# Sorted rows emptied by DMA step by step ahead of the scatters, in place of late padding; two tile tables, the first in pieces in the last group

## The chip, the cores and the metric

One NeuronCore of a Trainium2 chip runs the kernel. The metric is the device time of one execution in microseconds (us), the median of three runs. Below, PE is TensorE, DVE VectorE, ACT ScalarE, POOL GpSimd and SP SyncE.

## What is computed

64 sequences of 64 tokens with 128 features (4,096 tokens) go through cross attention with 16 heads of 64, and then through a layer of 8 experts of which each token uses one, that of the nearest centroid. In float32:

```python
x = x + xattn(layernorm(x), ctx, ctx)            # 16 heads, softmax(q k / 8) v, @ Wo
h = layernorm(x)                                 # the experts' layer works on this
xn = h * (scale * rsqrt(mean(h ** 2) + 1e-6))
ids = argmin(dist2(xn, centroids))               # 8 experts
a, g = split(xn @ up_w[e])                       # 2 x 256 wide
y = (a * silu(g)) @ down_w[e]                    # for e = ids of the token
x = x + (y + h)
```

## The kernel before

**Tiling.** Tokens go in 32 tiles of 128 (a step each), four steps to a group, 8 groups (`GROUPS`). The first seven groups run `group` on each engine, the last group (step s = 28 to 31) and the tail behind it are written out by hand. Each engine executes its own list in order, and semaphores join the lists: where an engine waits, all that is behind it on that engine waits too.

**A step of attention.** PE multiplies the `scores` of step s (L646), the projections of the next group (`unit`, L628, and `context_values`, L636), turns the probabilities of step s-1 (`turn_probs`, L659), multiplies them with the values (`attend`, L680) and projects step s-2 (`project`, L693). DVE subtracts the maximum (`less_top`, L1182 and L1183), ACT takes the exponential (L991), DVE sums it (`sum_up`, L1188 and L1189), and POOL multiplies by the inverse (`normalise`, L517). ACT copies what PE made out of PSUM (`attended_out`, L1000, first in each of its steps; `probs_out`, L995).

**Sorting by expert.** For each group of tokens, a group late: DVE measures the residual (`gather_x2`, `measure_x2`), POOL takes the roots (`root_x2`, L458) and normalises (`norm_x2`, `scaled`), PE turns the rows (`turn_normed`) and multiplies by the centroids (`dots`), DVE picks the expert (`add_norms`, `choose`, L1234 to L1251), PE counts ranks (`ranks`), DVE makes the row number (`places`, L1257 to L1263). POOL then writes the group's 512 rows into the table `sorted_rows` in HBM with four indirect DMAs (`scatter`, L536). The table has a region of 4,224 rows of 260 floats (1,040 bytes) for each expert, with no gaps between the rows of an expert.

**The experts' tail.** PE takes tiles of 128 sorted rows of one expert two at a time (pair q of 20, `FPAIRS`; 39 tiles, `FT`). SP reads each tile into one of 20 buffers (`rows_in`, L394). Then `turn_rows` (PE, L843), `rows_rounded` (ACT, L1090), `rows_rest` (DVE, L1393), `up` (PE, L876), `gates` (ACT, L1100), `gated_acts` (DVE, L1401), `turn_act` (PE, L865), `act_turned` (ACT, L1095), `down` (PE, L857), `results` (DVE, L1410, into one of `FO` = 8 buffers) and `store` (POOL, L586, indirect to the token's place in the output; rows that name no token are dropped). `down` of pair q-2 stands ahead of `up` of pair q.

**Which tile is whose.** A tile table says for each tile its expert (`t_experts`, read by PE) and first row (`t_row`, read by SP). DVE makes it from the counts (`counts` on PE, `take_counts`, `spread_tiles`, `name_tiles` on DVE), three times: for 12 tiles from the whole tiles of the first five groups (in the group before the last, steps 25 and 26), for 8 more from seven groups (at pair 3), and for the other 20 from all (at pair 6), `EARLY = (12, 20)`, `EARLY_GROUPS = (5, 7)`. Before the last 20 tiles are read, the rows behind each expert's last one must hold no token: `place_pads` (DVE) finds their place, and SP and ACT each write four tiles of `pad_row` there (L410, L1152), SP ahead of reading the last tiles.

Of the kernel before, what the change touches and what calls it, by code (L numbers as in the profile page):

```python
# [38 lines left out]
FO = 8  # L39
# [3 lines left out]
EARLY = (12, 20)  # L43
EARLY_GROUPS = (5, 7)
assert all(g * TPG - EXPERTS + 1 >= n for n, g in zip(EARLY, EARLY_GROUPS))
FPAIRS = (FT + 1) // 2
LATE = 2 * FPAIRS - EARLY[1]
# [14 lines left out]
def xattn_ffn(nc, x, ctx_t, wq, wk, wv, wo, scale, cent_t, up_w, down_w, out):  # L62
# [5 lines left out]
    with ExitStack() as es:  # L68
# [90 lines left out]
        count_i = sb("count_i", [P, EXPERTS], I32)  # L159
        ntile = sb("ntile", [P, EXPERTS])  # L160
        used = sb("used", [P, EXPERTS + 1])
        used_rows = sb("used_rows", [P, 1])
# [5 lines left out]
        pad_at = sb("pad_at", [P, EXPERTS])  # L168
        pad_i = sb("pad_i", [P, EXPERTS], I32)
        part_f = sb("part_f", [P, 1])  # L170
        pad_row = sb("pad_row", [P, ROW])
        tile_no = sb("tile_no", [P, LATE])
        tile_e = sb("tile_e", [P, LATE])
        tile_r = sb("tile_r", [P, LATE])
        pair_e = sb("pair_e", [P, FPAIRS + 4])
        four_e = sb("four_e", [P, FPAIRS + 2])
# [95 lines left out]
        pads_found = sem("pads_found")  # L272
        padded = sem("padded")
# [66 lines left out]
        def _(sp):  # L340
# [73 lines left out]
            for j in range(EARLY[1], FT):  # L414
                rows_in(j)
# [5 lines left out]
        def _(pool):  # L421
# [182 lines left out]
        def _(pe):  # L604
# [333 lines left out]
            for q in range(3, FPAIRS + 2):  # L938
# [11 lines left out]
                if q < FPAIRS:  # L950
                    turn_rows(q)
# [560 lines left out]
```

## Time and profile before

| | us |
|---|---|
| median of 3 runs | 443.94 (442.87 to 445.77) |
| the profiled execution, its time | 444.18 |
| its span (first to last instruction) | 442.3 |
| PE busy | 395.8 (89%) |
| DVE, ACT, POOL busy | 279.2, 244.8, 247.6 |

The profile is one execution. A span is cut into 40 slices of 11 us in the first view; the timeline gives instructions in order of time with the idle time before them and what ended it; a group of the same instructions in a row is one line. PEclk is TensorE's granted clock in tenths of full speed.

### The profile page before, as it was taken

Reading aid. Unit: us, or ns where it says so; the run is one execution under the profiler, and the core shown is the slowest. Engines: PE = TensorE matmul, PEld = TensorE weight load, DVE = VectorE, ACT = ScalarE, POOL = GpSimd, SP = SyncE. Lnnn points to the kernel's source line nnn. Section 1 sums busy time; section 2 is a strip of 40 time slices with the busy share of each in tenths; the row PEclk is TensorE's granted clock in tenths of the full one; section 3 lists DMA queues with packets and bytes.
Section 4 is the critical chain, followed back from the end, with each engine's and each line's share of the span. In section 5 each row is a group of like instructions: output and inputs, shape, how many; then the busy total and the mean of one; then the engine's idle time right before and its main releaser. Section 6 shows DMA issues by size and latency. Waiting matters only on the chain.

```text
span 442.3 us, 14598 instructions
## 1 busy us (share of the span) xinstructions
PE 395.8 (89%) x6017; PEld 328.1 (74%) x6017; DVE 279.2 (63%) x770; ACT 244.8 (55%) x516; POOL 247.6 (56%) x282
## 2 busy tenths in 40 slices
PE   8989999989998998999999999969997856689990
PEld 4667878878886887888788878848886645578870
DVE  3485576577756764876686588766774457735440
ACT  5647656656665665666646666535566423245540
POOL 4332326827665665568475747641556184667773
PEclk9999999999999999999999999988999998979996
DMA  8900101101111111120210001001910012646210
GB/s 265 322 27 25 50 3 50 48 26 51 51 49 50 40 36 50 50 74 12 64 50 27 27 2 52 1 25 25 326 40 1 2 62 56 197 135 163 66 36 3
DMA packets 23648, 29.21 MB, mean 66 GB/s; under 512 B 2803, under 2 KB 17653, under 8 KB 23456
## 3 DMA queue, kind: packets, MB, share of 16 engines
q1 hardware_dynamic: 19648, 21.00, 15.5%
q0 software_dynamic: 2832, 6.50, 4.2%
q8 instruction: 48, 0.79, 0.8%
q10 hardware_dynamic: 1104, 0.79, 0.6%
q14 instruction: 16, 0.13, 0.1%
HBM read 18.63 MB, written 10.11 MB: 65 GB/s over the span
## 4 chain that ended last, share of the span: by engine, by line
PE 61%; POOL 12%; DVE 10%; issue 9%; ACT 5%; DMA 1%; POOLq 0%
PE bank L628 18%; PE bank L693 11%; PE bank L636 10%; POOL out L586 8%; PE bank L680 7%; PE bank L646 7%; PE bank L659 5%; POOL spare_p L317 2%; DVE top L1182 2%; DVE soft L1183 2%; PE bank L709 1%; POOL sorted_rows L536 1%; DVE total L1188 1%; ACT turned L995 1%; ACT soft L991 1%
## 5 line engine op out<-in xcount | busy, mean ns | idle before, releaser
L517 POOL TENSOR_TENSOR soft<-soft,inv 128x1024 f32<-128x1024 f32 x32 | 60.9, 1903 | 95.1 <-DVE inv L1189 95.1
L982 ACT COPY qk<-bank 128x512 f32<-128x512 f32 x104 | 60.4, 583 | 35.4 <-PE bank L628 33.0
L693 PEld LDWEIGHTS bank<-wo_sb,attended 128*128 128x128 f32 x512 | 66.6, 191 | 8.8 <-ACT attended L1000 2.1
L693 PE MATMUL bank<-wo_sb,attended 128*128 128x128 f32 x512 | 67.9, 276 | 2.6 <-ACT attended L1000 1.6
L636 PE MATMUL bank<-rounded 128*128 128x512 f32 x192 | 62.6, 430 | 5.9 <-ACT dot L1005 1.6
L1182 DVE TENSOR_REDUCE top<-bank 128x8 f32<-128x512 f32 x64 | 43.9, 685 | 35.7 <-PE bank L646 35.6
L1000 ACT COPY attended<-bank 128x512 f32<-128x512 f32 x64 | 34.3, 588 | 57.0 <-PE bank L680 57.0
L628 PE MATMUL bank<-rounded,parts 128*128 128x512 f32 x192 | 58.2, 417 | 2.2 <-ACT qk L982 1.2
L628 PE MATMUL bank<-x_hi,parts 128*128 128x512 f32 x128 | 53.4, 426 | 1.8 <-ACT qk L982 1.8
L1188 DVE TENSOR_REDUCE total<-soft 128x16 f32<-128x1024 f32 x32 | 38.9, 1215 | 17.5 <-ACT soft L991 17.5
L995 ACT COPY turned<-bank 128x512 f32<-128x512 f32 x64 | 37.2, 590 | 18.6 <-PE bank L659 18.5
L636 PEld LDWEIGHTS bank<-rounded 128*128 128x128 f32 x192 | 31.6, 191 | 19.2 <-issue 7.4
L1183 DVE TENSOR_TENSOR soft<-bank,top 128x512 f32<-128x512 f32 x64 | 44.3, 692 | 2.2
L876 PE MATMUL bank<-parts,fxT 128*128 x78 | 32.1, 453 | 14.9 <-DVE fxT L1393 14.8
L586 POOL DMA_INDIRECT out<-qk x39 | 38.9, 997 | 11.0 <-issue 11.0
L646 PE MATMUL bank<-qk 64*64 64x64 f32 x2048 | 37.8, 222 | 4.8 <-issue 4.8
L680 PEld LDWEIGHTS bank<-turned,values 64*64 64x64 f32 x2048 | 33.7, 137 | 10.2 <-issue 9.7
L991 ACT ACTIVATE soft<-soft 128x1024 f32<-128x1024 f32 x32 | 34.0, 1062 | 11.1 <-DVE soft L1183 11.0
L628 PEld LDWEIGHTS bank<-rounded,parts 128*128 128x128 f32 x192 | 32.7, 189 | 9.5 <-ACT qk L982 2.0
L646 PEld LDWEIGHTS bank<-qk 64*64 64x64 f32 x2048 | 34.5, 138 | 6.1 <-issue 6.1
L680 PE MATMUL bank<-turned,values 64*64 64x64 f32 x2048 | 38.2, 224 | 0.0
L659 PE MATMUL bank<-ident,soft 128*128 128x128 f32 x256 | 37.8, 273 | 0.5 <-POOL soft L517 0.5
(161 smaller groups left out, 681.9 us busy)
## 6 DMA issues: line engine op xcount, KB each, us to landing
qk<-sorted_rows SPq DMA_DIRECT2D x39, 130.0 KB, 2.2
ctxT<-ctx_t SPq DMA_DIRECT2D x8, 256.0 KB, 2.7
upw<-up_w SPq DMA_DIRECT2D x1, 2048.0 KB, 13.1
up_high<-fxT SPq DMA_DIRECT2D x8, 256.0 KB, 3.2
parts<-up_high SPq DMA_DIRECT2D x1, 2048.0 KB, 8.7
xin<-x SPq DMA_DIRECT2D x7, 256.0 KB, 3.1
xres<-x SPq DMA_DIRECT2D x7, 256.0 KB, 2.9
out<-qk POOLq DMA_INDIRECT x39, 2.3
```

Source lines behind the costliest of these rows:

```text
L517: nc.gpsimd.tensor_tensor(rows_of, rows_of, inv[:, b2].unsqueeze(2).to_broadcast([P, HEADS, SEQ]), ALU.mult).then_inc(normed, 1)
L586: pool.indirect_dma_start(out=out, out_offset=bass.IndirectOffsetOnAxis(ap=frow[:, j % FB, ID_AT:ID_AT + 1].bitcast(U32), axis=0), in_=fou ...
L628: last = mm(bank[:, :], w[:, at], c, start=(n == 0), stop=(n == 2))
L636: last = mm(KV_BANK[1][:, :], c[:, par, at], w[:, half], start=(n == 0), stop=(n == 2))
L646: last = mm(S_BANK[odd][c * SEQ:(c + 1) * SEQ, (2 * i + b) * SEQ:(2 * i + b + 1) * SEQ], qk[r, par, PAIRS + 2 * i + c, at], qk[r, par, 2 * ...
L659: last = nc.tensor.transpose(bank[:, i * P:(i + 1) * P], soft[:, b2, half, 2 * i:2 * i + 2].rearrange("p b k -> p (b k)"), ident[:])
L680: last = mm(O_BANK[b][p * HD:(p + 1) * HD, j * SEQ:(j + 1) * SEQ], values[r, slot, h * HD:(h + 1) * HD], turned[r, b2, p, j * SEQ:(j + 1) ...
L693: last = mm(Y_BANK[:, 0:D], attended[:, b2, j, :], wo_sb[:, j, :], start=(j == 0), stop=(j == PAIRS - 1), skip_group_check=True)
L982: copy(qk[:, par, u, :], bank[:]).then_inc(unit_act_out, 1)
L1182: seq.then(v.tensor_reduce(top[:, odd], bank, AX_X, ALU.max))
L1183: v.tensor_tensor(soft[:, b2, odd], bank, top[:, odd].unsqueeze(2).to_broadcast([P, PAIRS, SEQ]), ALU.subtract).then_inc(shifted, 1)
L1188: seq.then(v.tensor_reduce(total[:], soft[:, b2].rearrange("p a n k -> p (a n) k"), AX_X, ALU.add))
```

## The change

**Emptying.** `place_pads` and the pad DMAs go. In their place ACT issues one DMA at the head of each of the 32 steps, `empty_rows(s)`: it writes `pad_row` to rows 128 s to 128 s + 127 of all eight experts' regions (1,024 rows), and one more ahead of the first step for the last 128 rows of each region. A group's scatter waits for its own four (`emptied[g]`).

**Two tile tables.** One for 16 tiles from six groups, one for the other 24 from all groups. The first is made in the last group, in pieces: `tiles_upto` in step 28, `spread_tiles` in step 29, `name_tiles` in step 30, each between `add_residual` and `sum_up` on DVE, and `use_tiles` in the tail. Both are made of fewer operations (13 and 13, with 6 of `use_tiles`). The second is made at pair 7. `FO` goes from 8 to 16.

**Order.** On POOL, `root_x2(last)` stands ahead of the scatter of group 6, which is now behind the whole attention, and `scatter(last)` behind `store(1)`. On PE, `turn_normed`, `dots` and `ranks` of groups 6 and 7 come later, and `turn_rows(0)` ahead of the next to last `attend`. On DVE, `measure_x2` moves from step 29 to 31, and `rows_rest(3)` ahead of the norms. On ACT, the Silu table is loaded behind `attended_out`.

The diff, cut to its core:

```diff
-FO = 8
+FO = 16
-EARLY = (12, 20)
-EARLY_GROUPS = (5, 7)
+EARLY = 16
+EARLY_GROUPS = 6
@@ SP
-            sp.wait_ge(tiles_found, 1)
-            sp.wait_ge(scattered, 16 * (TPG * EARLY_GROUPS[0] + 1))
+            sp.wait_ge(tiles_found, 2)
+            sp.wait_ge(scattered, 16 * (TPG * EARLY_GROUPS + 1))
             sp.wait_ge(scores_ready, TILES - TPG)
-            for j in range(EARLY[0]):
+            for j in range(EARLY):
                 rows_in(j)
-            sp.wait_ge(tiles_found, 2)
-            sp.wait_ge(scattered, 16 * (TPG * EARLY_GROUPS[1] + 1))
-            for j in range(EARLY[0], EARLY[1]):
-                rows_in(j)
-            sp.wait_ge(pads_found, 1)
-            for e in range(EXPERTS // 2):
-                row = sp.value_load(pad_i[0:1, e:e + 1], min_val=0, max_val=EXPERTS * REGION - P)
-                sp.dma_start(table[bass.ds(row, P), :], pad_row[:]).then_inc(padded, 16)
-            sp.wait_ge(tiles_found, 3)
-            sp.wait_ge(padded, 16 * EXPERTS)
+            sp.wait_ge(tiles_found, 4)
+            sp.wait_ge(emptied[GROUPS], 16)
             sp.wait_ge(scattered, 16 * (TILES + 1))
@@ POOL
+                pool.wait_ge(emptied[g], 16 * TPG)
             normalise(s + 1, 1)
+            normalise(s + 2, 0)
             root_x2(last - 1)
+            normalise(s + 3, 1)
             norm_x2(last - 1, 1 - par)
-            normalise(s + 2, 0)
             scaled(last - 1, 1 - par)
-            normalise(s + 3, 1)
             residual(last - 1, 1 - par)
-            scatter(last - 1, 1 - par)
...
             root_x2(last)
+            scatter(last - 1, 1 - par)
             store(0)
             residual(last, par)
             store(1)
-            store(2)
             scatter(last, par)
-            for q in range(3, FPAIRS):
+            for q in range(2, FPAIRS):
                 store(q)
@@ PE
                 scores(t, par)
                 if t == 0:
+                    counts(EARLY_GROUPS, KV_BANK[0])
...
+                    pe.wait_ge(shifted, 2 * TILES)
+                    turn_rows(0)
                 attend(s - 1, (t + 3) % TPG, 1 - b2)
-            turn_normed(last - 1, 1 - par, KV_BANK[1])
-            pe.wait_ge(tiles_found, 1)
+            project(s - 1, 0, 0)
+            project(s - 1, 0, 1)
             pe.wait_ge(up_hi_in, 16)
             pe.wait_ge(up_rest, UP_PIECES)
-            pe.wait_ge(shifted, 2 * TILES)
-            turn_rows(0)
-            project(s - 1, 0, 0)
-            project(s - 1, 0, 1)
-            dots(last - 1, T_BANK)
...
-            ranks(last - 1, T_BANK)
...
             down(0, e)
-            pe.wait_ge(x2_done, TILES)
-            counts(EARLY_GROUPS[1], Y_BANK)
+            turn_normed(last - 1, 1 - par, T_BANK)
             turn_act(1)
             up(2, e)
+            dots(last - 1, T_BANK)
             for q in range(3, FPAIRS + 2):
                 if q == 4:
-                    pe.wait_ge(ranks_taken, last)
-                    turn_normed(last, par, T_BANK)
+                    pe.wait_ge(dots_taken, last)
+                    ranks(last - 1, T_BANK)
                 if q == 5:
+                    dots(last, T_BANK)
+                if q == 6:
+                    pe.wait_ge(dots_taken, GROUPS)
                     ranks(last, T_BANK)
-                if q == 6:
+                if q == 7:
                     pe.wait_ge(ranks_taken, GROUPS)
                     counts(GROUPS, T_BANK)
+                if q == EARLY // 2:
+                    pe.wait_ge(tiles_found, 4)
                 if q < FPAIRS:
                     turn_rows(q)
                 e = experts(q)
                 down(q - 2, e)
                 if q == 4:
-                    pe.wait_ge(counts_taken, 2)
-                    dots(last, Y_BANK)
+                    pe.wait_ge(ranks_taken, last)
+                    turn_normed(last, par, T_BANK)
@@ ACT
+            of_experts = table[0:EXPERTS * REGION, :].rearrange("(e r) w -> r e w", e=EXPERTS)
+            def empty_rows(tile):
+                sc.dma_start(of_experts[tile * P:(tile + 1) * P],
+                             pad_row[:].unsqueeze(1).to_broadcast([P, EXPERTS, ROW])).then_inc(emptied[tile // TPG], 16)
+            sc.wait_ge(consts_made, 2)
+            empty_rows(TILES)
             def group(g, par, has_prev):
                 for t in range(TPG):
+                    empty_rows(s)
...
-                if q == 6:
-                    sc.wait_ge(pads_found, 1)
-                    for e in range(EXPERTS // 2, EXPERTS):
-                        row = sc.value_load(pad_i[0:1, e:e + 1], min_val=0, max_val=EXPERTS * REGION - P)
-                        sc.dma_start(table[bass.ds(row, P), :], pad_row[:]).then_inc(padded, 16)
@@ DVE
-                    if t == 1 and g == GROUPS - 2:
+                    if t == 0 and g == GROUPS - 2:
                         seq.mark(v.memset(pair_e[:], 0.0))
-                        seq.then(v.memset(used[:], 0.0))
-                        whole_tiles(EARLY[0])
-                    if t == 2 and g == GROUPS - 2:
-                        name_tiles(0, EARLY[0])
-                        use_tiles(EARLY[0])
+                        seq.mark(v.memset(used[:], 0.0))
+                        seq.mark(v.memset(used_stride[:], float(REGION)))
+                        seq.then(v.tensor_scalar(first_row[:], tile_no[:], float(P), None, ALU.mult))
+            def tiles_upto(half):
+                seq.then(v.tensor_scalar(upto_count[:], count[:], 1.0 / P, half * (0.5 - 0.5 / P), ALU.mult, ALU.add))
+                seq.then(v.tensor_tensor(ntile[:], upto_count[:], used[:, 0:EXPERTS], ALU.subtract))
...
+            take_counts(1, KV_BANK[0])
             less_top(s, 0)
             add_residual(s - 2, last - 1, 2, 1 - par)
-            gather_x2(last - 1, 1 - par, range(TPG - 1))
+            tiles_upto(-1)
             sum_up(s, 0)
             less_top(s + 1, 1)
             add_residual(s - 1, last - 1, 3, 1 - par)
+            spread_tiles(EARLY)
             sum_up(s + 1, 1)
-            measure_x2(last - 1, 1 - par, TPG - 1)
             less_top(s + 2, 0)
             add_residual(s, last, 0, par)
+            name_tiles(0, EARLY)
+            gather_x2(last - 1, 1 - par, range(TPG - 1))
             sum_up(s + 2, 0)
             less_top(s + 3, 1)
             add_residual(s + 1, last, 1, par)
+            measure_x2(last - 1, 1 - par, TPG - 1)
             sum_up(s + 3, 1)
             rows_rest(0)
-            add_norms(last - 1)
-            choose(last - 1)
...
             gated_acts(2)
+            rows_rest(3)
+            add_norms(last - 1)
+            choose(last - 1)
             dve.wait_ge(root2_done, last + 1)
...
                 results(q - 2)
                 if q == 4:
+                    places(last - 1, 1 - par)
+                if q == 5:
                     add_norms(last)
                     choose(last)
-                if q == 5:
+                if q == 6:
                     places(last, par)
-                if q == 6:
-                    take_counts(3, T_BANK)
-                    place_pads()
+                if q == 7:
+                    take_counts(2, T_BANK)
+                    tiles_upto(1)
                 if q < FPAIRS:
                     gated_acts(q)
-                if q == 3:
-                    take_counts(2, Y_BANK)
-                    whole_tiles(EARLY[1] - EARLY[0])
-                    name_tiles(EARLY[0], EARLY[1] - EARLY[0])
-                    use_tiles(EARLY[1] - EARLY[0])
-                if q == 6:
-                    other_tiles()
+                if q == 7:
+                    spread_tiles(LATE)
+                    name_tiles(EARLY, LATE)
```

## Rows read from the trace of the kernel before

**Rows 1.** The page's 40 slices: granted clock of TensorE in tenths.
```profile
PEclk9999999999999999999999999988999998979996
```

**Rows 2.** Timeline of PE (start, length, what): `scores` that open groups 5, 6, 7.
```profile
222.87 1.11 PE L646 MATMUL bank<-qk 64*64 64x64 f32 x64
...
263.12 1.11 PE L646 MATMUL bank<-qk 64*64 64x64 f32 x64
...
310.03 1.11 PE L646 MATMUL bank<-qk 64*64 64x64 f32 x64
```

**Rows 3.** Timeline of DVE in group 6: first and last operation of the first table.
```profile
282.74 0.17 DVE L1366 CAST count_i<-count 128x8 int32<-128x8 f32 x1
...
288.57 0.23 DVE L1343 TENSOR_SCALAR tile_r<-tile_r,used_rows 128x12 f32<-128x12 f32 x1
```

**Rows 4.** Timeline of the last group: an operation of `measure_x2`, and the Silu table.
```profile
324.90 1.40 DVE L1226 TENSOR_SCALAR spread<-mv 128x4 f32<-128x4 f32 x1
...
337.73 1.28 ACT L1116 ACT_TABLE_LOAD   x1
```

**Rows 5.** Timeline of PE in the tail: first matmul of up(3), up(7), up(8), up(10).
```profile
362.74 0.74 PE L876 MATMUL bank<-parts,fxT 128*128 x1 [4.94 <-DVE fxT L1393]
...
388.25 0.79 PE L876 MATMUL bank<-parts,fxT 128*128 x1 [4.51 <-DVE fxT L1393]
...
393.67 0.48 PE L876 MATMUL bank<-parts,fxT 128*128 x1
...
400.08 0.49 PE L876 MATMUL bank<-parts,fxT 128*128 x1
```

**Rows 6.** Waits of PE from 340 to 395: us in total, times, longest.
```profile
PE bank L876 <- DVE fxT L1393: 14.8, 4, 4.9
```

**Rows 7.** Timeline of DVE in the tail: a scaling; first and last operation of a choice.
```profile
359.76 1.11 DVE L1451 TENSOR_SCALAR xl<-x,mv,root 128x128 f32<-128x128 f32 x4 [2.63 <-POOL root L458]
...
372.31 0.20 DVE L1234 TENSOR_TENSOR norms<-norm,cent_norm 128x32 f32<-128x32 f32 x1
...
373.70 0.19 DVE L1251 TENSOR_TENSOR onehot<-expert_m,chosen 128x32 bf16<-128x32 f32 x1
```

**Rows 8.** Timeline of POOL: scatter of group 6, store(0), residual, end of store(1).
```profile
352.74 0.19 POOL L317 TENSOR_TENSOR spare_p<-part_f 128x1 f32<-128x1 f32 x1 [9.66 <-DVE place_u L1263]
...
357.05 0.96 POOL L536 DMA_INDIRECT sorted_rows<-rows,place_u  x1 [0.31 <-issue]
...
359.69 0.20 POOL L317 TENSOR_TENSOR spare_p<-part_f 128x1 f32<-128x1 f32 x1
...
362.49 1.30 POOL L523 TENSOR_TENSOR rows<-x,xl 128x512 f32<-128x512 f32 x1
...
366.22 0.99 POOL L586 DMA_INDIRECT out<-qk  x1 [0.16 <-issue]
```

**Rows 9.** The page's DMA issues: what, engine, count, KB, us from issue to landing.
```profile
qk<-sorted_rows SPq DMA_DIRECT2D x39, 130.0 KB, 2.2
...
out<-qk POOLq DMA_INDIRECT x39, 2.3
```

**Rows 10.** Timeline: end of the second tile table on DVE, and SP's reads behind it.
```profile
370.84 0.06 DVE L1358 MEMSET spare_v<- 128x1 f32 x1
...
371.65 7.95 SPq L394 DMA_DIRECT2D qk<-sorted_rows  x8
```

**Rows 11.** Timeline of ACT: the shortest wait ahead of `attended_out` in groups 0 to 6.
```profile
282.82 1.07 ACT L1000 COPY attended<-bank 128x512 f32<-128x512 f32 x2 [1.57 <-PE bank L680]
```

**Rows 12.** Single lines, SP's issues of `wo` and `up_w`: ns min/median/max.
```profile
L356 SPq DMA_DIRECT2D wo_sb<-wo x1: 434/434/434, 5.8 to 5.8; - x1
...
L357 SPq DMA_DIRECT2D upw<-up_w x1: 3264/3264/3264, 6.3 to 6.3; - x1
```

**Rows 13.** The page's DMA queues, that of ACT: packets, MB, share of 16 engines.
```profile
q10 hardware_dynamic: 1104, 0.79, 0.6%
```

**Rows 14.** Timeline of PE: behind one of four stalls inside `scores`, step 12.
```profile
141.80 0.34 PE L646 MATMUL bank<-qk 64*64 64x64 f32 x8 [1.57 <-issue]
```

More of the change, by code:

```diff
@@ L38 @@
 FB = 20
-FO = 8
+FO = 16
 FT = TILES + EXPERTS - 1
-EARLY = (12, 20)
-EARLY_GROUPS = (5, 7)
-assert all(g * TPG - EXPERTS + 1 >= n for n, g in zip(EARLY, EARLY_GROUPS))
+EARLY = 16
+EARLY_GROUPS = 6
+assert EARLY_GROUPS * TPG - EXPERTS + 1 >= EARLY
 FPAIRS = (FT + 1) // 2
-LATE = 2 * FPAIRS - EARLY[1]
+LATE = 2 * FPAIRS - EARLY
 UNITS = HEADS
@@ L271, in xattn_ffn @@
         counts_taken = sem("counts_taken")
-        pads_found = sem("pads_found")
-        padded = sem("padded")
+        emptied = [sem(f"group{g}_emptied") for g in range(GROUPS + 1)]
         tiles_found = sem("tiles_found")
@@ L815, in group @@
                     next_values(0)
-                    if t == 0 and g == GROUPS - 2:
-                        pe.wait_ge(shifted, 2 * s + 1)
-                        counts(EARLY_GROUPS[0], S_BANK[0])
                     next_unit(3)
@@ L1115, in _ @@
                     values_out(s + 1, t + 1, 1)
+            s = TILES - 1
+            rows_rounded(0)
+            attended_out(s - 1, 0)
             nc.scalar.activation(spare_s[:], part_f[:], ACT.Silu)
-            s = TILES - 1
-            attended_out(s - 1, 0)
-            normed_out(last - 1, KV_BANK[1])
-            square_rows(last - 1, 1 - par, range(TPG))
-            rows_rounded(0)
-            take_dots(last - 1, T_BANK)
             gates(0)
@@ L1128, in _ @@
             attended_out(s, 1)
-            take_ranks(last - 1, T_BANK)
             act_turned(0)
             rows_rounded(2)
+            square_rows(last - 1, 1 - par, range(TPG))
+            normed_out(last - 1, T_BANK)
             act_turned(1)
             gates(2)
+            take_dots(last - 1, T_BANK)
             for q in range(3, FPAIRS + 1):
                 if q == 4:
-                    normed_out(last, T_BANK)
+                    take_ranks(last - 1, T_BANK)
                 if q == 5:
+                    take_dots(last, T_BANK)
+                if q == 6:
                     take_ranks(last, T_BANK)
@@ L1307, in group @@
                         measure_x2(g - 1, 1 - par, TPG - 1)
-                    if t == 0 and g == GROUPS - 2:
-                        take_counts(1, S_BANK[0])
                     if UNITS_PER_STEP * t + 3 in DVE_UNITS:
@@ L1330, in spread_tiles, with take_counts @@
+            def take_counts(n, bank):
+                dve.wait_ge(counts_ready, n)
+                v.tensor_copy(count[:], bank[:, 0:EXPERTS]).then_inc(counts_taken, 1)
+                dve.wait_ge(counts_taken, n)
+            def tiles_upto(half):
+                seq.then(v.tensor_scalar(upto_count[:], count[:], 1.0 / P, half * (0.5 - 0.5 / P), ALU.mult, ALU.add))
+                seq.then(v.tensor_tensor(ntile[:], upto_count[:], used[:, 0:EXPERTS], ALU.subtract))
                 seq.then(v.tensor_tensor(upto_n[:], upto[:], ntile[:].unsqueeze(1).to_broadcast([P, EXPERTS, EXPERTS]),
@@ L1374, in use_tiles @@
                 seq.then(v.tensor_tensor(cumul[:], cumul[:], ntile[:], ALU.subtract))
-                seq.mark(v.tensor_tensor(used[:, 0:EXPERTS], used[:, 0:EXPERTS], spent[:], ALU.add))
                 seq.then(v.tensor_scalar(cumul[:], cumul[:], float(n), None, ALU.min))
-                seq.then(v.tensor_tensor(used[:, 0:EXPERTS], used[:, 0:EXPERTS], cumul[:], ALU.subtract))
-            def place_pads():
-                seq.mark(v.tensor_tensor(pad_at[:], count[:], region_of[:], ALU.add))
-                seq.then(v.tensor_scalar(count_i[:], count[:], float(P - 1), None, ALU.add))
-                seq.mark(v.tensor_scalar(count_i[:], count_i[:], P.bit_length() - 1, None, ALU.logical_shift_right))
-                seq.wait()
-                v.tensor_copy(pad_i[:], pad_at[:]).then_inc(pads_found, 1)
-            def other_tiles():
-                seq.then(v.tensor_copy(ntile[:], count_i[:]))
-                spread_tiles(LATE)
-                name_tiles(EARLY[1], LATE)
+                seq.then(v.tensor_tensor(used[:, 0:EXPERTS], spent[:], cumul[:], ALU.subtract))
+                seq.mark(v.tensor_tensor(spent[:], used[:, 1:], used[:, 0:EXPERTS], ALU.subtract))
+                seq.then(v.tensor_scalar(first_row[:], tile_no[:], used[:, 0:1], float(P), ALU.add, ALU.mult))
+                seq.then(v.tensor_scalar(used_stride[:], spent[:], float(P), float(REGION), ALU.mult, ALU.add))
             def rows_rest(q):
@@ L1441, in _ @@
             rows_rest(1)
+            use_tiles(EARLY)
             gated_acts(1)
-            places(last - 1, 1 - par)
             rows_rest(2)
@@ L1454, in _ @@
             dve.wait_ge(xl_done, last + 1)
-            dve.wait_ge(scattered, 16 * (TPG * last + 1))
+            dve.wait_ge(scattered, 16 * (TPG * last + 1 - TPG))
             for t in range(TPG):
```

64 lines of the change are left out of this document (23 added, 41 removed).

## Prediction

> **What bounds the kernel now.** I read the 40 slices first: the granted clock is 9 (full) nearly everywhere and drops only late [rows 1]. The attention stage runs in groups of four steps, and TensorE (PE) sets its pace: group 5 takes 263.12 - 222.87 = 40.25 us from one first `scores` to the next, group 6 takes 310.03 - 263.12 = 46.91 us [rows 2]. The only thing that group 6 has more is the first tile table: DVE works on it from 282.74 to 288.80 in one block [rows 3], the next step's `less_top` stands behind it, and with it PE. So that table costs 46.91 - 40.25 = **6.66 us**, the slow clock after it included.
>
> The tail (from 340 on) runs the expert pairs. Undisturbed, a pair takes (400.08 - 393.67) / 2 = 3.2 us [rows 5], and PE sets that pace. Before that, PE waits four times, 14.8 us in all, for DVE's `rows_rest` (fxT) [rows 6]: once 1.8 us at pair 1, then 4.9 us ahead of up(3), at 362.74 (the root of group 7 stands on POOL behind the scatter of group 6), then 14.8 - 1.8 - 4.9 - 4.5 = 3.6 us ahead of up(4) (second tile table on DVE), and 4.5 us ahead of up(7), at 388.25 (last tile table on DVE, pad DMAs on ACT). A matmul there takes 0.79 us where one at 393.67 takes 0.48 [rows 5]: that is the level of 1.2 GHz against 2.4, after each such idle stretch.
>
> **The change part by part.** I keep the trace's own times and count group 6 at the end.
>
> *Group 6.* `counts`, `take_counts` and the table leave it. Three memsets and one small multiplication stay in its step 0, some 0.5 us on DVE, covered by DVE's wait for `scores` at the next step. Gain 6.7 us (6.66); if the cover were gone, 6.2.
>
> *Emptying, 33 DMAs on ACT.* Each writes 128 x 8 rows of 1,040 B, 1.06 MB, together 35 MB. The pads of before are such rows: the queue of ACT shows 1,104 packets in 0.6% of 16 engines' span [rows 13], 0.006 x 442.3 x 16 / 1,104 = 38 ns each, of 0.79 MB / 1,104 = 716 B; by size up to 55 ns for 1,040 B. Times 64 packets per engine that is 2.5 to 3.6 us of a step of 10 us: the queue is empty again before the next. Nothing waits for them: a group's rows are scattered four steps after they were emptied. The next context and x tiles, which share the engines, are needed more than ten microseconds after they are asked for. What remains is ACT's time to issue. Lower bound: 0.43 us, the weights `wo`, also 1,024 pieces, on an idle-enough queue. Upper: 3.26 us, `up_w`, 1,024 pieces, issued right behind it [rows 12]. I take 0.43, because it is the size before it in the queue that separates the two, and here a whole step lies between. The DMA stands ahead of `attended_out`, where ACT waits at least 1.57 us for PE in groups 0 to 6 [rows 11]; so it is hidden up to 1.57. Only the first two, back to back, make the second wait some 3 us, against 3.1 us that ACT idles there: +0.3.
>
> *TensorE's own instructions.* PE was already idle 1.57 us in the middle of `scores` for "issue" [rows 14]; there are four such stalls (0.9 to 1.6 us, one in eight steps). The emptying data moves just then. I add **1.2 us** (0.3 us at each of the four); from nothing up to 0.4 us at each of 32 steps, 12.8.
> The Trainium skill, page "Runtime: NRT & Kernel Launch", section "Instruction fetch mechanics", says that the next block of instructions is fetched by DMA during the present one and that a crossing is mostly hidden; by that the term is 0. Its page "DMA: Bandwidth & Descriptors", section "Issuing engines are not separate DMA queues", says that all DMAs interleave on the same 16 engines, which speaks against this change; by the trace the first is true in 28 of 32 steps.
>
> *Last group (steps 28 to 31).* `counts` for six groups +0.3 us on PE. The table now comes in pieces, each ahead of `sum_up`, which POOL's product and PE's `turn_probs` wait for, so each is on the chain. DVE's small operations take (373.70 + 0.19 - 372.31) / 7 = 0.23 us in sequence [rows 7]. Step 28: 5 x 0.23 = 1.2 in place of a statistics piece of 0.7. Step 29: spread of 16 tiles, 5 operations on larger tiles, 1.5. Step 30: 3 x 0.23 = 0.7, and the 0.7 of statistics moved here. In return `measure_x2` leaves step 29: it took 2.7 us, one operation of 4 columns alone 1.40 [rows 4], and kept `less_top` of step 30 waiting; that goes to step 31. PE loses 0.9 us at step 28, another 1.6 at 29, gets 1.3 of it back at 30 (`less_top` no longer late), loses 0.4 at 31. Behind step 31 ACT copies the last attention before it loads the Silu table (1.28 us [rows 4]), and PE does the transposes, `dots` and `ranks` of group 6 later (-0.9). Sum +0.3 + 0.6 + 1.6 - 1.3 + 0.4 + 0.6 (`measure_x2` ahead of the last `sum_up`) - 1.3 - 0.9 = 0: **pair 1 starts where it did**. Bounds -1.5 and +3.3 (nothing taken back).
>
> *Pairs 2 to 7.* The root is now ahead of the scatter on POOL and `rows_rest(3)` ahead of the norms on DVE: the 4.9 us at up(3) go; in front of it now stand the moved transposes (0.5) and `dots` (1.0). up(3) starts at 362.7 - 4.9 + 1.5 = 359.3, `rows_rest(3)` ends 0.4 before. DVE then does in a row: choice of group 6 1.7, two scalings of 1.11 [rows 7], with their waits 2.4, results 0.5, products 0.85, rest 0.45, results 0.5, `places` 1.05: 7.5 us, so the places of group 6 are known at 358.9 + 7.5 = **366.4**. PE waits some 1.6 us for it at down(2). The 3.6 us at up(4) go.
> What is late next is POOL: from there it does, in this order, the scatter of group 6 (352.74 to 358.01: 5.3), store(0) (359.69 to 362.49: 2.8), the residual and store(1) (362.49 to 367.21: 4.7), and then the scatter of group 7, whose last DMA starts 357.05 - 352.74 = 4.3 after it [rows 8] and lands 2.3 later (as the stores; no row of a scatter's landing is used) [rows 9]: 366.4 + 5.3 + 2.8 + 4.7 + 4.3 + 2.3 = 385.8. The places of group 7 are known two pairs and a choice after 366.4, at about 375.4, and the late table, 13 operations behind the products of pair 7, at 382.8: both earlier. SP wakes and issues 0.75 later (370.90 to 371.65 [rows 10]), the second row block 1.1 behind the first (7.95 us for 8 [rows 10]), landing 2.2 [rows 9]: **390.0**. Now only 16 tiles were read early, so pair 8 needs this block, where before it had 20 tiles and pair 10 did. PE ends up(7) at about 379.6 and idles **10.4 us**, in one piece. It starts again at 390.0 on the slow clock: transposes, down(6), turn(7), 3.3 us: up(8) at 393.3, against 393.67 before [rows 5], but that and the next still at 1.2 GHz for some 1.5 us, which costs 0.9. The pairs behind it are **0.5 us later** than before. Four waits of 14.8 us have become one of 10.4 and one of 1.6 (pair 1 keeps its own), and what is left goes to the moved PE work. `FO` = 16 only lets POOL fall behind without holding DVE: 35 stores at 1.4 us from 384.5 end as the last results come.
>
> *Sum.* 442.3 - 6.7 + 0.3 + 1.2 + 0 + 0.5 = 437.6 us of span. The profiled execution took 444.18 with it, 1.9 outside: 439.5. The median of the three runs is 0.24 lower than 444.18: **439.3 us**, 1.1% less.
>
> **Rivals.**
> *A shorter hole (B).* If POOL reaches the scatter earlier, the table at 382.8 sets the time: rows at 382.8 + 0.75 + 1.1 + 2.2 = 386.9, 3.1 us less: 436.2. For it: the POOL terms are from rows, but the 366.4 is a walk; against it: 3 us of slack are needed.
> *No change (C).* The pieces in the last group stay wholly on the chain, +3.3, or the hole is as much longer: 442.6. For it: that chain has no idle engine at steps 28 to 30.
> *Contention (D).* The emptying slows PE's instruction supply or the small loads in every step: 12.8 - 1.2 = 11.6 more: 451. It turns the sign once 0.15 us are lost per step. Against it: in 28 of 32 steps PE has no such stall now [rows 14], and each emptying fills 2.5 to 3.6 us of a step, not all of it.
> *ACT held at the issue (E), the case on the other side.* If the sequencer is held while 1,024 pieces are described, as the 3.26 us of `up_w` could be read, each step loses 3.26 less 1.6 to 2.5 of cover, about 1.3 us, 28 times, and some 2.5 in the last four: 439.3 + 46 = 485. It decides from 1.57 us per issue on. Against it: `wo` has as many pieces and took 0.43.
>
> **How the numbers follow.** Forecast (437.5 to 442) 0.42, B 0.13, C 0.25, D 0.12, E 0.07, other 0.01. The time is the likeliest's. The range goes from 435 (B with 1.2 us off) to 447.5 (C, and the lower half of D); E and the upper half of D stay outside. A measurement of this kernel can tell about 1% from no change, that is 439.5 and 448.4: the forecast lies on the edge, so I give two thirds of it and B to faster, 0.43; C, the rest and some of D to same, 0.41; D and E to slower, 0.16.
>
> **What the profile would show.** Right: the steps of group 6 at 9.3 to 11 us; ACT's issues near 0.4 us and its wait ahead of `attended_out` 0.5 shorter; one PE wait of about 10 us between up(7) and up(8), ended by a row block whose SP wait is for the scatter, not for the table; no PE wait over 2 us at pairs 3 to 7. Wrong: ACT issues over 1.5 us, more or longer "issue" stalls in `scores`, steps of groups 0 to 5 longer than 40.25 us per group, or a wait at pair 8 of under 7 or over 14 us.

## The result and the profile after

The changed kernel takes **461.0 us** (median of 4 runs, 459.17 to 463.7), the kernel before 444.53 (4 runs) beside it: ratio 1.0378, 95% interval 1.0311 to 1.0445. It is slower; I had said 439.3 us, with 435 to 447.5 as the range. All ratios here leave out runs that are more than 1.5% above the fastest run of the same kernel. The profiled execution took 459.17 us, its span is 457.1.

The changed kernel's page: its 40 slices, ACT's and the instruction queue, the group of `scores`, and the emptying transfers (count, KB each, us from issue to landing).
```profile
PEclk9999999999998899999999999799999999969996
...
DMA  8983625444444344353443333323495411155310
...
q10 hardware_dynamic: 34848, 35.41, 23.8%
...
q8 instruction: 48, 0.79, 0.7%
...
L634 PE MATMUL bank<-qk 64*64 64x64 f32 x2048 | 38.8, 221 | 15.1 <-issue 15.1
...
sorted_rows<-pad_row ACTq DMA_DIRECT2D x33, 1040.0 KB, 5.4
```
ACT's queue has gone from 0.6% of the engines' span [rows 13] to 23.8%, as planned. What is new is in the group of `scores`: 15.1 us idle ahead of them (4.8 in the kernel before), released by nothing that the profile shows ("issue"). And the granted clock, at 9 in the first 26 slices of [rows 1], has dips at slices 13, 14 and 26.

The windows of the changed kernel from one group's first `scores` to the next, groups 1 to 6, and then to the end (columns: length, busy time and count of PE, its weight loads, DVE, ACT, POOL; granted clock, DMA share, GB/s).
```profile
57.30:100.70 43.40, 39.95 (x714) 33.46 (x708) 27.77 (x68) 26.38 (x52) 22.20 (x19) 1.00 0.39 127
100.70:142.45 41.75, 39.88 (x713) 33.48 (x709) 28.28 (x73) 26.32 (x52) 26.49 (x24) 1.00 0.45 148
142.45:190.86 48.41, 42.57 (x715) 35.73 (x709) 28.60 (x73) 26.39 (x52) 26.42 (x24) 0.93 0.39 128
190.86:233.52 42.66, 39.65 (x714) 33.40 (x709) 28.27 (x73) 26.44 (x52) 26.42 (x24) 1.00 0.44 143
233.52:280.13 46.61, 41.47 (x714) 34.81 (x709) 28.46 (x73) 25.34 (x50) 23.93 (x22) 0.96 0.37 119
280.13:327.08 46.95, 42.19 (x715) 35.62 (x709) 27.93 (x77) 24.98 (x49) 22.63 (x21) 0.93 0.33 105
327.08:457.00 129.92, 99.63 (x1169) 84.30 (x1160) 70.88 (x228) 57.26 (x154) 78.37 (x111) 0.93 0.39 117
```
Before, an undisturbed group took 40.25 us, and group 6, with its table, 46.91 [rows 2]. Group 6 has lost the table and is still at 46.95: the 6.7 us are gained and lost again. Group 5 is longer by 6.4, group 3 by 5.0, against this window of the kernel before:
```profile
139.20:182.60 43.40, 40.02 (x717) 33.58 (x711) 28.25 (x73) 26.27 (x52) 26.42 (x24) 1.00 0.14 45
```
The last group opens 327.08 - 310.03 = 17.05 us later than in [rows 2]. From there to the end it takes 457.1 - 327.08 = 130.0 us, against 442.3 - 310.0 = 132.3: the tail gives back 2.3. 17.05 - 2.3 = 14.8 is the whole difference of the spans.

Where the long groups lose it, in the changed kernel's timeline of PE and ACT at the opening of group 5:
```profile
231.35 0.38 ACTq L1035 DMA_DIRECT2D sorted_rows<-pad_row  x1
...
232.54 1.16 PE L668 MATMUL bank<-turned,values 64*64 64x64 f32 x64
233.52 0.80 PE L634 MATMUL bank<-qk 64*64 64x64 f32 x41
238.20 0.92 PE L634 MATMUL bank<-qk 64*64 64x64 f32 x23 [3.88 <-issue]
239.05 1.65 PE L616 MATMUL bank<-rounded,parts 128*128 128x512 f32 x3
```
PE stops after 41 of 64 matmuls of one loop, all of whose operands are there, for 3.88 us. Behind it three matmuls take 1.65 us; in the kernel before, at 223.91, three such took 0.96. What is missing is PE's program. The queues in half-microsecond windows of the same stretch (packets, MB, share), the first at 235.0, the second at 235.5:
```profile
q10 hardware_dynamic: 124, 0.11, 70.6%
...
q8 instruction: 1, 0.02, 11.8%
q10 hardware_dynamic: 14, 0.01, 8.2%
```
The emptying runs from 232.2 on, and only among its last packets does one packet of the instruction queue start. It takes 0.9 us (11.8% of 16 engines' half microsecond), and over a microsecond after it is through PE goes on. The queue's 48 packets make 0.79 MB, 16 KB each; PE's 6,016 matmuls and as many weight loads are 12,032 instructions, 65 bytes each if all of it is theirs. `attend` and `scores` are 64 matmuls and 64 weight loads each, in 2.1 us: one packet's worth.

That these packets are PE's program can be counted in the trace. From the start of the 2nd packet to that of the 48th, PE has some 256 records (matmuls, weight loads and its sequencer's) per packet on average, which makes 64 bytes each. Every wait "<- issue" of 0.4 us and more in the attention, 65 of them in the traces of the eleven kernels of this document, stands where the number of PE's records so far leaves 193 over a multiple of 256, and ends 1.0 to 1.6 us after a packet of this queue is through. They lie at 13 places of PE's program; the kernel before stalls at 4 of them, the changed kernel at 10.

The wait for the end of a burst is no single case either. Of the 37 instruction packets that start from step 1 to step 27, 21 start when at most 11 packets of a burst are left; in the version with the emptying inside the step (below) none of the same 37 does. But the burst does not explain all of a delay. In the version without the emptying (below) the packet of the rows above starts just before PE passes the place that is one packet's worth (256 records) ahead of the stall (217.15 against 218.45). Here PE passes that place at 228.85, 3.4 us before the burst begins, and the packet starts at 235.90. What keeps it back until the burst is there stays open; the packet before it had started late too, at 226.64, behind a burst that ended at 226.0.

The slow clock adds to the price. Windows of the changed kernel at the three stalls of over 3 us:
```profile
145.70:152.50 6.80, 5.57 (x27) 4.76 (x26) 3.99 (x14) 2.50 (x4) 2.25 (x3) 0.50 0.18 62
...
237.90:241.30 3.40, 3.10 (x31) 2.58 (x30) 2.06 (x4) 0.57 (x1) 1.42 (x2) 0.50 0.28 94
292.50:299.30 6.80, 5.48 (x27) 4.68 (x28) 2.67 (x4) 2.22 (x4) 0.00 (x0) 0.50 0.01 2
```
The first and the last of these windows begin 1.2 and 1.3 us before the stall ends. Half of full speed (1.2 GHz in place of 2.4) for 17.0 us costs up to 8.5. Groups 0 to 6 are 23.9 us longer than before, group 6 counted against 40.25. The stalls of over 0.4 us in the groups add up to 19.6 us in the timeline, in the kernel before to 3.5, so 16.1 are theirs. The other 7.8 are what is left, not a measurement of their own; the clock's 8.5 at most covers them.

### The profile page after: what moved, and what is told of

Read it like the earlier page. It is cut to its first block, busy times and chain, and to the rows that moved or that the text cites. A ratio compares the mean times of both kernels' runs of the same rounds, so it can differ in the third digit from the quotient of the medians.

```text
span 457.1 us, 14532 instructions
## 1 busy us (share of the span) xinstructions
PE 398.1 (87%) x6016; PEld 329.3 (72%) x6016; DVE 273.3 (60%) x726; ACT 245.7 (54%) x516; POOL 248.0 (54%) x282
## 3 DMA queue, kind: packets, MB, share of 16 engines
q10 hardware_dynamic: 34848, 35.41, 23.8%
## 4 chain that ended last, share of the span: by engine, by line
PE 65%; issue 12%; POOL 10%; DVE 6%; ACT 3%; DMA 2%; POOLq 0%; SPq 0%
PE bank L616 19%; PE bank L681 11%; PE bank L624 10%; PE bank L634 7%; PE bank L668 6%; PE bank L647 6%; POOL out L574 4%; POOL soft L505 2%; PE bank L859 1%; POOL spare_p L314 1%; DVE x_lo L1193 1%; PE bank L697 1%; DVE total L1180 1%; PE bank L840 1%; ACT turned L979 1%
## 5 line engine op out<-in xcount | busy, mean ns | idle before, releaser
L681 PEld LDWEIGHTS bank<-wo_sb,attended 128*128 128x128 f32 x512 | 68.3, 195 | 9.1 <-ACT attended L984 2.0
L1174 DVE TENSOR_REDUCE top<-bank 128x8 f32<-128x512 f32 x64 | 43.8, 684 | 47.7 <-PE bank L634 47.7
L681 PE MATMUL bank<-wo_sb,attended 128*128 128x128 f32 x512 | 69.4, 279 | 2.7 <-ACT attended L984 1.6
L616 PE MATMUL bank<-rounded,parts 128*128 128x512 f32 x192 | 61.7, 437 | 1.3 <-ACT qk L966 1.2
L634 PE MATMUL bank<-qk 64*64 64x64 f32 x2048 | 38.8, 221 | 15.1 <-issue 15.1
L1175 DVE TENSOR_TENSOR soft<-bank,top 128x512 f32<-128x512 f32 x64 | 44.3, 692 | 2.2
L647 PE MATMUL bank<-ident,soft 128*128 128x128 f32 x256 | 39.3, 280 | 6.3 <-issue 3.8
L616 PEld LDWEIGHTS bank<-rounded,parts 128*128 128x128 f32 x192 | 34.7, 200 | 11.0 <-issue 2.5
L647 PEld LDWEIGHTS bank<-ident,soft 128*128 128x128 f32 x256 | 31.8, 145 | 9.9 <-POOL soft L505 3.1
L525 POOL DMA_INDIRECT sorted_rows<-rows,place_u x32 | 31.9, 996 | 8.6 <-issue 8.6
```

Of the source, the lines that this page charges most:

```text
L616: last = mm(bank[:, :], w[:, at], c, start=(n == 0), stop=(n == 2))
L634: last = mm(S_BANK[odd][c * SEQ:(c + 1) * SEQ, (2 * i + b) * SEQ:(2 * i + b + 1) * SEQ], qk[r, par, PAIRS + 2 * i + c, at], qk[r, par, 2 * ...
L647: last = nc.tensor.transpose(bank[:, i * P:(i + 1) * P], soft[:, b2, half, 2 * i:2 * i + 2].rearrange("p b k -> p (b k)"), ident[:])
L681: last = mm(Y_BANK[:, 0:D], attended[:, b2, j, :], wo_sb[:, j, :], start=(j == 0), stop=(j == PAIRS - 1), skip_group_check=True)
L1174: seq.then(v.tensor_reduce(top[:, odd], bank, AX_X, ALU.max))
L1175: v.tensor_tensor(soft[:, b2, odd], bank, top[:, odd].unsqueeze(2).to_broadcast([P, PAIRS, SEQ]), ALU.subtract).then_inc(shifted, 1)
```

## The experiments

Theory 1: PE's instructions arrive late while an emptying burst is in flight. Rivals: the loss lies in the other parts of the change (theory 2); ACT pays for the issues (theory 3); the written bytes take time from everything (theory 4). All ran beside the kernel before, whose median was 442.49 in the first four, 443.91 in the next three, 441.41 in the last two.

**The emptying alone, added to the kernel before.**
```diff
+                    empty_rows(s)                          # head of each step on ACT
+                pool.wait_ge(emptied[g], 16 * TPG)         # ahead of each scatter
```


> The kernel before with one thing added: ACT issues the 33 emptying transfers at the head of each step, and POOL waits for them ahead of each group's scatters; the late padding stays. Theory 1, PE's instructions come late while a whole emptying burst (1,024 packets, about 3.6 us) is in flight: the changed kernel lost 23.7 us in the groups by this, so 444.5 + 23.7 = 468 us, with rows 'PE <- issue' of over 3 us at some openings of steps. Theory 2, the loss lies in the other parts of the change (tile tables, the order of the last two groups): 444.5 us, within 1. Theory 3, the emptying costs its issues on ACT (33 x 0.38 = 12.5 us, if none of it is hidden): 457 us, and the steps get longer evenly, not by single stalls.

468.95 us, ratio 1.0612 (1.053 to 1.0693). Its waits of PE: us in total, times, longest.
```profile
PE bank L650 <- issue: 16.9, 7, 3.9
...
PE bank L663 <- issue: 3.5, 2, 2.2
```
The emptying makes all of the loss, where the rest of the change is absent. Theory 2 falls.

**The change without the emptying.**
```diff
-                    empty_rows(s)
-                pool.wait_ge(emptied[g], 16 * TPG)
+                    place_pads()                           # DVE, behind take_counts(2)
+            # SP and ACT: four pads each, as in the kernel before
```


> The changed kernel without the emptying, the eight late pads written as before, once the last counts are there (their table is found ahead of the late tile table); all else as changed. Theory 1 (instructions behind the burst): all 23.7 us of the groups come back, 461.0 - 23.7 = 437.3 us, within 1.5; group 6 then opens at 263.1 and takes 40.25 instead of 46.6 us. Theory 2 (other parts): 461. Theory 3 (issues on ACT): 461 - 12.5 = 448.5. My prediction's terms less the emptying's +0.3: 439.

438.52 us, ratio 0.9897 (0.9803 to 0.999). The groups take 42.1, 40.3, 43.4, 40.2, 40.2 and, for group 6, 39.9 us: the table's 6.7 us come back. Here the late pads stand ahead of the late rows on SP: PE's hole before up(8) is 11.0 us, and from the last group's opening to the end it takes 436.4 - 303.5 = 132.9 us.

**The same emptying, elsewhere in the step.**
```diff
-                    empty_rows(s)
                     ...
                     if follows:
                         probs_out(s - 1, (t + 1) % 2, 0)
+                    empty_rows(s)
```


> The changed kernel with each step's emptying issued a few operations later on ACT, behind the first rounding of the probabilities, in place of the head of the step: the same 33 transfers, bytes and packets, but the burst then lies beside the long products of the units and not beside attend and scores, where PE eats some 256 instructions in under 2 us. Theory 1: the stalls of over 3 us are gone and those left are as in the kernel before: 437 to 443 us. Theory 3 (issues on ACT) and theory 4 (35 MB of writes take memory time from all other transfers, wherever they lie): 461 us, within 2.

434.37 us, ratio 0.9836 (0.9759 to 0.9914): 26.6 us less than the changed kernel, with the same 33 transfers, bytes and issues (35.41 MB in ACT's queue). The windows of groups 1 to 6 and of the rest (columns as above), and its issue waits:
```profile
57.40:98.50 41.10, 39.84 (x717) 33.49 (x710) 27.57 (x68) 26.25 (x52) 22.19 (x19) 1.00 0.43 138
98.50:138.80 40.30, 39.55 (x721) 33.36 (x714) 28.34 (x73) 26.25 (x52) 26.44 (x24) 1.00 0.48 154
138.80:180.20 41.40, 39.62 (x711) 33.32 (x703) 28.14 (x73) 26.26 (x52) 26.42 (x24) 1.00 0.47 150
180.20:220.70 40.50, 39.66 (x716) 33.32 (x711) 28.25 (x73) 26.41 (x52) 26.42 (x24) 1.00 0.48 153
220.70:261.00 40.30, 39.55 (x721) 33.37 (x717) 28.31 (x73) 25.23 (x50) 23.93 (x22) 1.00 0.42 135
261.00:300.90 39.90, 39.24 (x715) 33.28 (x710) 27.78 (x77) 24.74 (x49) 22.64 (x21) 1.00 0.43 136
300.90:431.70 130.80, 101.39 (x1168) 86.09 (x1160) 69.75 (x228) 57.41 (x154) 78.21 (x111) 0.92 0.40 116
```
```profile
PE bank L634 <- issue: 1.5, 2, 1.0
```
The DMA engines are busier than in the changed kernel (0.42 to 0.48 against 0.33 to 0.45), and PE waits less ahead of `scores` than in the kernel before (1.5 us against 4.8). So neither the bytes nor the issues cost anything that these runs can tell. The instruction queue of this run, from the start to 216.0, to 216.5, and then that half microsecond alone with ACT's queue:
```profile
q8 instruction: 26, 0.43, 0.8%
...
q8 instruction: 27, 0.44, 0.9%
...
q10 hardware_dynamic: 157, 0.16, 98.5%
q8 instruction: 1, 0.02, 11.8%
```
PE's program is the same in both, so packets can be counted off: the 27th is the one that started at 235.5 to 236.0 in the changed kernel, inside the opening of group 5. Here it starts some 5.5 us after a step's `scores`, in the middle of a burst too (so a packet does not always wait for the end of one). But PE then has the unit products before it, which eat few instructions (29 matmuls from 211.7 to 216.1 us, 64 in 1.1 us of `scores`): it does not run dry.

**An eighth, a half, and all of the emptying, at the head of the step.** All three keep the late pads, so that the table stays whole; the last empties everything.
```diff
-                sc.dma_start(of_experts[tile * P:(tile + 1) * P],
-                             pad_row[:].unsqueeze(1).to_broadcast([P, EXPERTS, ROW]))
+                sc.dma_start(of_experts[tile * P:(tile + 1) * P, 0:n],     # n = 1, 4, 8
+                             pad_row[:].unsqueeze(1).to_broadcast([P, n, ROW]))
```


> The late pads kept as in e2_after_minus_emptying, and the 33 transfers at the head of each step kept too, but each empties one expert's 128 rows in place of all eight: as many issues, an eighth of the packets and bytes (a burst of about 0.45 us). Theory 1: the wait for instructions can't exceed the burst, so at most 0.45 us in each of some 13 stalls over the run without any, mostly nothing: 437 to 441 us. Theory 3 (issues on ACT): what e2_after_minus_emptying gains is not gained here, 461 - 0 = 461 us if issues are all of it. Theory 4 (bytes): an eighth of 23.7 us stays, 440.3 us.

439.37 us, ratio 0.9945 (0.991 to 0.998). As many issues as the changed kernel (0.34 us each on ACT, against 0.38), and the time is, within the runs' spread, that of the version without any: ACT's issues are not the cause. Each describes an eighth of the pieces here; the version with the emptying inside the step has all of them, and does not pay either.

> As e4_emptying_one_expert (late pads kept, issue at the head of each step), but each transfer empties four experts' rows, half of the changed kernel's bytes: a burst of some 1.8 us. Theory 1a, PE's wait is bounded by what is left of the burst, and the clock's low stretch follows each long wait: no single wait over 1.6 + 1.8 us, and a time that grows with the burst, on a line from 439.4 (0.45 us) to the changed kernel with late pads, about 463.7 (3.6 us): 449.8 us. Theory 1b, PE has about 2 us of instructions in hand, so that only a burst longer than that reaches it: at most 443 us, and no wait over 2 us.

445.98 us, ratio 1.0104 (0.9997 to 1.0211). Neither form of the theory hit: the time lies between 443 and 449.8. The longest wait stayed at 2.0 us, as form 1b had it, but there are five:
```profile
PE bank L644 <- issue: 6.5, 5, 2.0
```

> The series of e4 and e5 at its full size: late pads kept, each of the 33 transfers at the head of its step, all eight experts' rows (a burst of 3.6 us). The series so far: none 438.5, one expert 439.4, four 446.0 us. If the cost is what the burst reaches beyond some microsecond or so that PE has in hand, it grows faster than the burst: the changed kernel's 461.0 plus the late pads' 2.7 us of hole, 463.7. If it were the bytes, a straight line through 439.4 and 446.0: 439.4 + 6.6 x 7/3 = 454.8 us.

461.0 us, ratio 1.0413 (1.0333 to 1.0493). Its groups 3 and 5 take 47.5 and 45.8 us. With bursts of 0, 0.45, 1.8 and 3.6 us (the middle two as shares of the last) the times are 438.5, 439.4, 446.0 and 461.0: 0.9 (within the spread of the runs), then 6.6, then 15.0 us more. The last is 6.2 above the straight line and 2.7 below my 463.7: the price grows faster than the burst. The clock makes part of that. Groups 3 and 5 of the half burst, then 3, 5 and 6 of the full one:
```profile
139.80:185.40 45.60, 41.67 (x718) 35.11 (x713) 28.62 (x73) 26.36 (x52) 26.42 (x24) 0.96 0.27 90
226.40:269.40 43.00, 40.05 (x713) 33.70 (x709) 28.25 (x73) 25.17 (x50) 23.92 (x22) 1.00 0.23 77
```
```profile
142.40:189.90 47.50, 41.66 (x718) 35.05 (x712) 28.59 (x73) 26.40 (x52) 26.45 (x24) 0.96 0.39 131
232.50:278.40 45.90, 41.27 (x721) 34.70 (x716) 28.50 (x73) 25.36 (x50) 23.95 (x22) 0.96 0.36 121
278.40:324.90 46.50, 42.45 (x713) 35.89 (x707) 27.91 (x77) 24.86 (x49) 22.64 (x21) 0.93 0.33 106
```
The mean clock is under 1 in one window of the half burst, in three of the full one: 0.04 x 45.6 = 1.8 us against 0.04 x 47.5 + 0.04 x 45.9 + 0.07 x 46.5 = 7.0, so some 5 of the 15 us.

**The emptying just ahead of `attend`.**
```diff
                     values_out(s + 1, (t + 1) % TPG)
+                    empty_rows(s)
                     head(3)
```


> The changed kernel with each step's emptying of the groups issued behind the step's last rounding of the values, some 1 us before attend and scores: the burst of 3.6 us then covers all of these 256 instructions of PE. The last group keeps its place at the head of the step. Theory 1 (what counts is that the burst lies on the stretch in which PE eats instructions fastest): the loss stays, 455 to 470 us, with waits '<- issue' of over 2 us at attend or scores. Rival (any place off the head of the step helps, as e3_emptying_inside_step did; ACT's order is the cause): 434 to 438 us.

467.52 us (four runs, 459.98 to 473.33), ratio 1.0464 (1.0326 to 1.0603), which rests on the two of 459.98 and 465.59; the profile is of one of 469.45. Leaving the head of the step is not what helps. Its waits of PE:
```profile
PE bank L634 <- issue: 20.4, 8, 3.3
...
PE bank L647 <- issue: 3.6, 2, 2.3
```
Every group from 1 to 6 is now long (46.2, 45.3, 48.6, 44.3, 47.8, 45.5 us). Of three places in ACT's order, the two whose burst lies on `attend` and `scores` cost 20 us and more, the third nothing. In time these two are nearly one: both bursts last from 1 to 2 us before `scores` to about 2 us behind its start in most steps, that of the third place begins 3.4 us or more behind it. So it is the moment of the burst that counts, and not the place in ACT's order.

**The kernel before, with the emptying inside the step**: the first kernel of this section with the place of the third, nothing else.

> The kernel before, with all 33 emptying transfers as in e1_before_plus_emptying (468.95 us there) and late pads kept, but issued inside the step as in e3_emptying_inside_step; nothing else differs from e1. Theory 1: the whole cost of the emptying in e1 is its place, so the time is that of the kernel before, 444 us, within 1.5 (group 3 may lose or save 2 us by where its own stalls fall). Rival: what e3 gained came from its own tile tables, and before with the emptying stays over 450.

445.01 us, ratio 1.0049 (1.0002 to 1.0095), 24 us less than the first run of this section. The place of the emptying alone makes the loss, with or without the rest of the change.

**POOL's last scatter first**, on the version with the emptying inside the step.
```diff
             residual(last, par)
-            store(1)
             scatter(last, par)
+            store(1)
```


> e3_emptying_inside_step with POOL's last scatter ahead of the second pair of stores: in e3_emptying_inside_step POOL had the last places at 365.5 us, issued two stores up to 368.2 and only then the scatter (368.38 to 373.16), and PE's hole before up(8) was 8.9 us; DVE had the late tile table at 372.4. Without the stores in front the scatter lands about 2.8 us sooner, at 372.7 and so no later than the table: the hole is 6.1 us and the time 434.4 - 2.8 = 431.6 us, less some tenths if the clock stays up. Rival: SP or the stores' slots are next, and the time stays 434.4.

433.94 us, ratio 0.9811 (0.9731 to 0.9891): against 434.37 nothing that can be told. The hole did shrink, from 8.3 to 6.4 us:
```profile
PE bank L826 <- DMA qk<-sorted_rows: 7.0, 2, 6.4
```
and from the last group's opening to the end it took 431.6 - 302.5 = 129.1 us, 1.7 less than the 130.8 there. I expected 2.8: counted from that opening, the scatter starts 2.5 sooner (367.50 - 302.5 = 65.0 against 368.38 - 300.9 = 67.5), up(8) 2.4 sooner, and 0.7 of it is lost behind. But in this run the last group opened 1.6 us later, nearly all of it in group 3 (43.2 against 41.4 us, with an issue stall of 1.33 at 172.49 that the other lacks), and that ate it.

## Why the prediction was wrong

**The step that failed** is the term for TensorE's own instructions: "I add 1.2 us (0.3 us at each of the four); from nothing up to 0.4 us at each of 32 steps, 12.8". It measured 23.9 us by the groups' lengths, 22.5 to 26.6 by the runs (461.0 - 438.5, 468.95 - 445.0 and 461.0 - 434.4), beyond its upper bound. I had the right row, [rows 14], and the right kind of rival (D, 451 us, chance 0.12), with the size wrong in two ways:

- I let the transfer of the instructions become a little slower, at four places. It waits instead, in most cases, for the end of a burst of 3.6 us, and PE stalls at 10 places: six times 0.5 to 1.6 us, once 2.2 and three times 3.4 to 3.9, where the kernel before has four stalls of 0.9 to 1.6.
- I gave an idle microsecond its own length only. At each stall of over 3 us the clock goes to half speed for 3.4 to 6.8 us, which costs up to 8.5 us in all.

The argument against D, "in 28 of 32 steps PE has no such stall now", counted the steps that stall and not how close the others are: with the burst PE stalls at seven places where it did not before. One packet of instructions is eaten by `attend` and `scores` in 2.1 us, and the burst was placed exactly there: it is issued ahead of `attended_out`, which waits for `attend`. The signs that I named for being wrong, more or longer "issue" stalls in `scores` and groups 0 to 5 longer than 40.25 us, are what the profile shows. The Trainium skill, page "Runtime: NRT & Kernel Launch", section "Instruction fetch mechanics", says that crossing from one block of instructions to the next is mostly hidden. With the emptying inside the step the trace agrees (1.5 us of such waits ahead of `scores`, 48 packets); at its head it does not (15.1). The Trainium skill, page "DMA: Bandwidth & Descriptors", section "Issuing engines are not separate DMA queues", says that DMAs started by the scalar, sync or gpsimd engine run on the same 16 engines and interleave. The rows at 235.5 us show a packet of instructions beside the emptying's. I cited this against the change without working out what it does to the one transfer that has 2 us to arrive in.

**What held.** *Group 6*: -6.7 forecast; without the stalls it takes 39.9 us against 46.9. *Issues on ACT*: 0.43 us taken, 0.38 seen (at 231.35 above, and as the median of the 33); rival E (from 1.57 us on) is out, by that row and by the run with the emptying inside the step. *The burst's length*: 2.5 to 3.6 forecast, 3.6 seen. *Last group*: 0 forecast; `rows_rest(1)` on DVE starts 362.62 - 327.08 = 35.5 us after the group's opening, against 346.44 - 310.03 = 36.4: -0.9, within its bounds.

**Another step that missed**, at no cost that the runs show: the +0.3 us for the second of the first two emptying transfers, which I let wait some 3 us as `up_w` behind `wo`. The two together took 1.02 us, so the second some 0.6:
```profile
20.28 1.02 ACTq L1035 DMA_DIRECT2D sorted_rows<-pad_row  x2
```
The size ahead of it in the queue is therefore not what makes 3.26 us of `up_w` [rows 12]; what does was not tried.

**The tail**, +0.5 forecast, came out at -2.3, -1.5 with the emptying inside the step. In us from the last group's opening, forecast and changed kernel:

| | forecast | measured |
|---|---|---|
| up(3) starts | 49.3 | 47.7 |
| places of group 6 | 56.4 | 54.0 |
| late tile table | 72.8 | 71.1 |
| SP reads the late rows | 76.5 | 74.4 |
| PE's hole | 10.4 | 8.5 |
| up(8) starts | 83.3 | 81.3 |

Each step has its place and order: the walk starts 1.6 us late at up(3), 0.9 of which is the last group's, and carries about 2 through. That the scatter and not the table ends the hole was right, as the changed kernel's POOL (last of four DMAs), DVE (last operation of the table) and SP show:
```profile
397.97 0.17 DVE L1347 SCALAR_TENSOR_TENSOR t_experts<-pair_e 128x14 int32<-128x14 f32 x1
...
398.20 0.96 POOL L525 DMA_INDIRECT sorted_rows<-rows,place_u  x1 [0.30 <-issue]
...
401.45 8.16 SPq L391 DMA_DIRECT2D qk<-sorted_rows  x8
```
The table is there 3.3 us before SP issues; the scatter's 2.3 us of landing end just ahead of it. Rival B's condition, POOL at the scatter sooner, was made in the last experiment: 2.4 us at up(8), for 3.1 forecast.

Without the failed term my sum would be 439.3 - 1.2 = 438.1 us; the change with its emptying inside the step took 434.4. Of the 3.7 us between them the tail has 2.0 (130.8 for 132.8) and group 3 2.0 (41.4 us against 43.4 before, whose own issue stalls of 1.57 and 1.05 us are shorter or gone there); the two make 4.0, 0.3 more than there is, which is within the runs' spread. Why those stalls moved was not tried.

## What to carry to other kernels

A transfer that nobody waits for is not free: place it by what else must move at that moment, and that includes each engine's own program. Look in the timeline for stretches where an engine runs hundreds of short instructions in a couple of microseconds, and keep bursts of many packets off them; here that alone turned a loss of 3.8% into a gain of 1.6%. A stall "<- issue" of a microsecond in a trace, in the middle of a loop whose operands are there, is the sign that such a stretch has no slack. What a burst adds to it can be bounded by the longest burst that can stand in front (here a stall came to 3.9 us with a burst of 3.6, to 2.0 with one of 1.8), with the slow clock behind it added. Count the places as well: stalls that all stand at one remainder of the instruction count show where the next ones can come.

## What the runs showed of the hardware

- One packet of 16 KB of the instruction queue started only among the last of ACT's 1,024 packets (232.2 to 235.9), and the engine waited 3.88 us. In steps 1 to 27 of the changed kernel 21 of 37 such packets started with at most 11 packets of a burst left. The queue's share over the whole run, 0.7% and 48 packets, gives no hint of it.
- A packet of instructions is 256 of PE's records. All 65 stalls of PE for its program in the attention (eleven traces, 0.4 us and more) stand at one remainder, 193, of the record count by 256, and end 1.0 to 1.6 us after a packet is through.
- A transfer of 1,024 pieces cost ACT 0.38 us to issue when one is issued per step of 10 us, and some 0.6 right behind another of its kind (20.28 us above); `up_w`, right behind `wo`, took SP 3.26 [rows 12].
- The price of a burst at the head of the step grows faster than its length: 0.9 us for 0.45 (within the runs' spread), 7.5 for 1.8, 22.5 for 3.6, in 32 steps (the shorter lengths are shares of the 3.6).
